# A graph layer on one core: selection blocks over all twelve steps, compared in pairs; a head from raw rows; a tail of one block

## The chip, the cores and the metric

One Trainium2 chip; the program runs on one of its cores. The metric is the device time of one execution in microseconds (us). Lower is better.

## The reference, cut to what matters

```python
src, dst = (edge_index[0], edge_index[1])            # 206250 edges, sorted by dst; 6250 nodes
w = jax.nn.silu(rbf @ We1 + be1) @ We2 + be2         # rbf: 206250 x 64, hidden size 128
m = w * (h[src] @ Wlin)
agg = jax.ops.segment_sum(m, dst, num_segments=h.shape[0])
out = jax.nn.silu(agg @ Wn1 + bn1) @ Wn2 + bn2
x = _layernorm(x + (h + out))                        # h is x
```

For each edge a weight vector is computed from its 64 features, multiplied with the transformed row of its source node, and summed over the edges of each destination node. A two-layer product over the sums, the doubled node row and a layer norm give the output. Everything is float32.

## The kernel before, in words

The edges are cut into 403 steps of 512 edges (four tiles of 128): 33 loops of 12 steps and a tail of 7. The nodes, padded to 6272, are 49 blocks of 128. `it` is the loop, `j` the step in it, `n = 12 it + j`.

**Head.** TensorE computes `x @ Wlin` for all nodes in 13 groups of up to four blocks (L536). ScalarE and VectorE copy the groups to `hl_y` in turn (L446, L702), and SyncE stores each to `hl_table` in DRAM (L341). When all 13 stores have landed, GpSimd starts to gather. ScalarE makes `hl_hi`, a rounded copy of `hl_y` (L455), and VectorE the rest `hl_lo = hl_y - hl_hi` (L746).

**A step.** GpSimd gathers the source rows of 512 edges into one of six slots of `hl_src` with four indirect DMAs (L407). It may run up to six steps ahead: a slot is free when VectorE's product that read it is done (`msg_ready`, counted in `rows_used`). TensorE computes the hidden layer two steps ahead (L560), ScalarE its silu (L463), TensorE the second product one step ahead (L547, L549). VectorE compares destination numbers to form `onehot` (L749), multiplies weights and gathered rows (`msg_sb`, L795), and TensorE sums the edges into a window of 32 nodes in two products: per tile (`window_parts`, L578, copied by ScalarE at L486) and over the four tiles (`window_sum`, L588, here called the fold product). VectorE adds the window to `aggT` one step later (`add_window`, L811).

**Selection instead of a gather.** In each loop the rows of step 11 (`PICK`) are not gathered. VectorE compares the 512 source numbers (`src_bc`) with the 128 node numbers of a block (`node_id`), for 49 blocks (L781), in a ring of 7, and TensorE multiplies `hl_hi` and `hl_lo` of the block with the result, adding all in `pick_ps` (L601, L603). So a loop has 44 gathers and 49 blocks. The blocks stand in steps 0 to 9 on VectorE (`pick_hots`, five a step, four in the last) and one step later on TensorE (`pick_blocks`), ahead of the fold product. ScalarE copies `pick_ps`, TensorE transposes it (L611), ScalarE places it in slot 5 of `hl_src` (L475). SyncE loads the numbers for the next loop when the last block is compared.

**Node parts.** In loops 11, 22 and 30, after step 3, the finished nodes get their second layer and norm (`part`). It is known from a flag whether every edge lies in its window and none comes late (`count_missed`, at the end of loop 0); if not, a second pass runs. After the tail the last nine blocks are done, behind both flag tests.

The order on each engine is as the code is written; engines meet at semaphores.

## Time and profile before

| | us |
|---|---|
| median of 3 runs (lowest to highest) | 1926.21 (1925.29 to 1928.33) |
| the profiled execution, its own time | 1926.98 |
| its span, first to last instruction | 1925.2 |

The span is what the rows below divide; 1.8 us of the profiled execution's time lie around it. The three runs differ by 0.16%.

### The profile page before, as it was taken

To read this page: it belongs to the slowest core of one execution; us is meant where nothing else is said; L and a number is where in the kernel's file an instruction comes from. 1 tells how busy PE (TensorE), PEld (TensorE's weight loads), DVE (VectorE), ACT (ScalarE), POOL (GpSimd) and SP (SyncE) were. 2 spreads that over 40 slices of the span, in tenths; PEclk is the share of its full clock that TensorE was granted. 3 is DMA by queue.
4 is the path that set the end of the run, shared out by engine and by line. 5 is a ranking of instruction groups with operands and counts; after the bars stand their busy time and mean duration, and the time that the engine had idled before them with its cause. 6 is when DMAs were issued, how large, how long until landed. Compare 5 with 4: busy or idle time off the path is not lost.

```text
span 1925.2 us, 40803 instructions
## 1 busy us (share of the span) xinstructions
PE 1798.5 (93%) x11882; PEld 1271.9 (66%) x12066; DVE 1530.7 (80%) x3016; ACT 445.2 (23%) x932; POOL 1412.5 (73%) x1489
## 2 busy tenths in 40 slices
PE   2979999999999989999999999989999999999995
PEld 2656666666666666666666666666676666666664
DVE  2888888888888878888888888878888888877883
ACT  2212222122222232222222222232221222222222
POOL 4777777777777777777777777776777777776773
PEclk7989999999999999999999999999999999999998
DMA  9423333233333233323333323333332332333231
GB/s 202 152 80 83 88 91 85 81 91 86 86 92 90 81 96 87 92 80 92 91 81 90 92 80 86 91 91 87 93 90 78 87 92 80 91 92 93 81 87 40
DMA packets 99965, 174.49 MB, mean 91 GB/s; under 512 B 46017, under 2 KB 59591, under 8 KB 99783
## 3 DMA queue, kind: packets, MB, share of 16 engines
q0 software_dynamic: 47360, 97.09, 19.2%
q1 hardware_dynamic: 47020, 73.38, 13.1%
q10 hardware_dynamic: 5531, 3.35, 0.9%
q8 instruction: 29, 0.48, 0.1%
q14 instruction: 25, 0.20, 0.0%
HBM read 167.28 MB, written 6.49 MB: 90 GB/s over the span
## 4 chain that ended last, share of the span: by engine, by line
PE 92%; issue 3%; ACT 2%; DVE 2%; DMA 1%; SPq 1%; DVEq 0%; ACTq 0%
PE pick_ps L601 24%; PE w_ps L549 20%; PE pick_ps L603 20%; PE h_ps L560 11%; PE part_ps L578 7%; PE w_ps L547 4%; PE agg_ps L588 3%; PE pick_ps L611 1%; ACT pick_sb L482 1%; DMA bn_sb<-in_bn 1%; PE h_ps L651 1%; DVE stats L824 0%; DVE hl_y L819 0%; PE h_ps L536 0%; PE w_ps L536 0%
## 5 line engine op out<-in xcount | busy, mean ns | idle before, releaser
L407 POOL DMA_INDIRECT hl_src<-hl_table,idx_sb x1480 | 1406.3, 950 | 486.3 <-issue 425.9
L781 DVE TENSOR_SCALAR hot_ring<-src_bc,node_id 128x513 fp32r<-128x513 int32 x1617 | 1088.7, 740 | 1.5 <-issue 0.3
L601 PE MATMUL pick_ps<-hot_ring,hl_hi 128*128 128x512 f32 x1617 | 719.7, 445 | 0.0
L603 PE MATMUL pick_ps<-hot_ring,hl_lo 128*128 128x512 f32 x1617 | 640.1, 396 | 0.0
L549 PE MATMUL w_ps<-We_sb,h_sb 128*128 128x128 f32 x3224 | 427.8, 276 | 32.8 <-issue 28.0
L601 PEld LDWEIGHTS pick_ps<-hot_ring,hl_hi 128*128 128x128 f32 x1617 | 305.0, 189 | 215.3 <-DVE hot_ring L781 174.7
L549 PEld LDWEIGHTS w_ps<-We_sb,h_sb 128*128 128x128 f32 x3224 | 430.3, 194 | 11.0
L486 ACT ACTIVATE part_sb<-part_ps 128x128 f32<-128x128 f32 x403 | 111.7, 277 | 1126.2 <-PE part_ps L578 1104.1
L603 PEld LDWEIGHTS pick_ps<-hot_ring,hl_lo 128*128 128x128 f32 x1617 | 307.8, 190 | 28.8
L795 DVE TENSOR_TENSOR msg_sb<-w_ps,hl_src 128x512 f32<-128x512 f32 x403 | 274.8, 682 | 52.1 <-ACT hl_src L475 46.2
L463 ACT ACTIVATE h_sb<-h_ps,be_sb 128x512 f32<-128x512 f32 x403 | 275.8, 685 | 168.7 <-PE h_ps L560 168.7
L811 DVE TENSOR_TENSOR aggT<-agg_ps,aggT 128x32 f32 x403 | 77.4, 192 | 266.8 <-PE agg_ps L588 258.2
L560 PE MATMUL h_ps<-rbf_sb,We_sb 64*128 64x512 f32 x806 | 232.3, 652 | 41.6 <-DMA bn_sb<-in_bn 31.2
L578 PE MATMUL part_ps<-msg_sb,onehot 128*32 128x128 f32 x3224 | 171.8, 283 | 12.3 <-issue 12.3
L588 PEld LDWEIGHTS agg_ps<-fold,part_sb 128*128 128x128 f32 x806 | 146.8, 189 | 30.7 <-ACT part_sb L486 1.5
L547 PEld LDWEIGHTS w_ps<-split_rows,ones 128*128 128x128 bf16 x403 | 38.9, 97 | 193.7 <-issue 187.8
L588 PE MATMUL agg_ps<-fold,part_sb 128*128 128x32 f32 x806 | 123.0, 234 | 0.8 <-ACT part_sb L486 0.8
L749 DVE TENSOR_TENSOR onehot<-const_ps,rel 128x128 f32<-128x128 f32 x403 | 113.8, 282 | 11.2 <-PE part_ps L578 10.2
L560 PEld LDWEIGHTS h_ps<-rbf_sb,We_sb 64*128 64x128 f32 x806 | 62.0, 187 | 83.3 <-issue 51.8
L578 PEld LDWEIGHTS part_ps<-msg_sb,onehot 128*32 128x32 f32 x3224 | 69.2, 107 | 31.8 <-issue 15.2
L547 PE MATMUL w_ps<-split_rows,ones 128*128 128x512 bf16 x222 | 86.6, 390 | 0.0
L482 ACT ACTIVATE pick_sb<-pick_ps 128x512 f32<-128x512 f32 x33 | 19.7, 597 | 78.7 <-PE pick_ps L603 78.7
(73 smaller groups left out, 249.4 us busy)
## 6 DMA issues: line engine op xcount, KB each, us to landing
rbf_sb<-in_rbfT SPq DMA_DIRECT2D x101, 512.0 KB, 3.5
hl_src<-hl_table,idx_sb POOLq DMA_INDIRECT x1480
src_bc<-picked_src SPq DMA_DIRECT2D x33, 171.0 KB
xT_sb<-in_xT SPq DMA_DIRECT2D x7, 448.0 KB, 5.8
hl_y<-in_x_rows SPq DMA_DIRECT2D x1, 3136.0 KB, 11.4
hl_table<-hl_y SPq DMA_DIRECT2D x12, 256.0 KB, 2.7
src_bc<-picked_src SPq DMA_DIRECT2D x33, 85.0 KB
idx_sb<-in_srcT SPq DMA_DIRECT2D x101, 8.0 KB
```

The lines of the kernel that those rows point to most:

```text
L407: pool.indirect_dma_start(hl_src[:, out_slot, t * H:(t + 1) * H], None, hl_table[:, :], bass.IndirectOffsetOnAxis(ap=slot_tile, axis=0)).t ...
L463: act.activation(h1_sb[:, j % 2, :], h1_ps[j % 2][:, :], ACT.Silu, bias=be1_sb[:, 0:1]).then_inc(silu_done, 1)
L547: pe.matmul(ps[:, 0:n * H], ones3[:, :], split_rows[:, k, 0:n * H], start=True, stop=False)
L549: last = pe.matmul(ps[:, t * H:(t + 1) * H], lhsT, rhs, start=False, stop=(t == n - 1))
L560: pe.matmul(h1_ps[i][:, :], We1_sb[i * K:(i + 1) * K, :], rbf_of(q + i), start=True, stop=True).then_inc(h1_ready, 1)
L578: last = pe.matmul(part_ps[t * WIN:(t + 1) * WIN, :], onehot[:, place, t * WIN:(t + 1) * WIN], msg_sb[:, place, t * H:(t + 1) * H], start= ...
L588: pe.matmul(agg_ps, part_sb[:, place, :], fold[:, :], start=True, stop=True)\
L601: pe.matmul(pick_ps[:, 0:PICK_COLS], hl_hi[:, b * H:(b + 1) * H], hot, start=(b == 0), stop=False)
L603: pe.matmul(pick_ps[:, 0:PICK_COLS], hl_lo[:, b * H:(b + 1) * H], hot, start=False, stop=(b == NBLK - 1)).then_inc(hot_used, 1)
L749: dve.tensor_tensor(out_ap.rearrange("p (t n) -> p t n", t=TILES), iota_ps[:, 0:width].unsqueeze(1).to_broadcast([P, TILES, width]), dst_c ...
L781: dve.tensor_scalar(hot_ring[:, b % RING, :], src_bc[:, :, 0:PICK_ROW], node_id[:, b:b + 1], None, ALU.is_equal).then_inc(hot_ready, 1)
L795: dve.tensor_tensor(msg_sb[:, place, :], w_ps[place][:, :], hl_src[:, j % SLOTS, :], ALU.mult).then_inc(msg_ready, 1)
```

## The change

The 49 blocks become 25 units: 24 pairs and one single block (`UNITS`). VectorE compares a pair with one `tensor_tensor` of 1024 columns instead of two `tensor_scalar` of 513, and the block's node numbers lie in PSUM (`node_id_ps`). Units stand in all twelve steps, two a step and three in one, made one step ahead of their product; batch 0 and batch 1 of a loop are made in steps 10 and 11 of the loop before it, from a second copy of the source numbers. The fold product comes in front of the units.

The rows of the first four steps (`raw`) are gathered from the input `x_rows` with indices that VectorE computes, and multiplied by `Wlin` afterwards: TensorE transposes them, ScalarE copies, TensorE multiplies, ScalarE places them in `hl_src`. Their 16 gathers wait only for the indices; the table's stores are waited for at step 4. `hl_hi` is made by groups, `hl_lo` in four pieces in steps 0 to 3. The clearing of `aggT` moves from GpSimd to VectorE. Weights are issued by ScalarE, ahead of its copies; the numbers of loop 0's selection are copied alone, those of the other loops after step 3.

Node parts stand in loops 11, 22, 31 and in the tail after step 3, with 15, 16, 14 and 3 blocks; one block is left after the last step. The tail is written twice behind the flag; in the common branch no further test stands between the last step and the last block.

```diff
-RING = 7
-BATCHES = 10
+PAIRS = 4
+RAW = 4
...
+    PARTS, GROUPS, done_blocks = [], [], 0
+    for it in (LOOPS // 3, 2 * LOOPS // 3, LOOPS - 2, LOOPS):
+        after = it * BODY + SPLIT_AT
+        blocks = (after * NPAD // NSUP - MARGIN) // P
+        first = len(GROUPS)
+        GROUPS += [(b, min(blocks, b + ROWS)) for b in range(done_blocks, blocks, ROWS)]
+        PARTS.append((it, first, len(GROUPS)))
+        assert blocks > done_blocks and TAIL > SPLIT_AT + 1
...
+    UNITS = [(b, min(NBLK, b + 2)) for b in range(0, NBLK, 2)]
+    NUNIT = len(UNITS)
+    assert (NUNIT - 1) % PAIRS == 0
+    BATCH = [range(NUNIT * i // BODY, NUNIT * (i + 1) // BODY) for i in range(BODY)]
+    BATCH_AT_0 = [range(NUNIT * i // (PICK - RAW), NUNIT * (i + 1) // (PICK - RAW)) for i in range(PICK - RAW)]
+    PIECES = [(NBLK * i // RAW * H, NBLK * (i + 1) // RAW * H) for i in range(RAW)]
...
+        node_id_ps = const_ps[:, WIDE + 2:WIDE + 2 + NBLK]
...
+        def units_at(it, j):
+
+            if j == BODY:
+                it, j = it + 1, 0
+            if isinstance(it, int) and it == 0 and j < PICK:
+                return (0, BATCH_AT_0[j - RAW]) if j >= RAW else None
+            if j == PICK:
+                it, j = it + 1, -1
+            if isinstance(it, int) and it >= LOOPS:
+                return None
+            return it, BATCH[j + 1]
+
...
+        def hot_place(unit):
+
+            return 2 * (unit % PAIRS) if unit < NUNIT - 1 else 2 * PAIRS
...
+        def run_end(eng, step, part, last_sum, second, passed=lambda: None):
+
+            def slow():
+                for j in range(TAIL):
+                    step(LOOPS, j)
+                last_sum()
+                if_missed(eng, second)
+                passed()
+                for n, (_, g0, g1) in enumerate(PARTS):
+                    part(n, g0, g1, None)
                 part(len(PARTS), *LAST_PART, None)
-            return early, rest
+
+            def fast():
+                for j in range(TAIL):
+                    step(LOOPS, j)
+                    if j == SPLIT_AT:
+                        part(len(PARTS) - 1, *PARTS[-1][1:], LOOPS * BODY + SPLIT_AT)
+                last_sum()
+                part(len(PARTS), *LAST_PART, NSUP)
+            if_late(eng, True, slow)
+            if_late(eng, False, fast)
 
...
+            sp.dma_start(idx_sb[:, 0, :], srcT[0, :, :]).then_inc(idx_loaded[0], 16)
...
+            sp.dma_start(dst_i[:, :], dstT).then_inc(dst_loaded, 16)
+            sp.dma_start(first_bc[:, :], first_dst.partition_broadcast(P)).then_inc(dst_loaded, 16)
+            sp.dma_start(rbf_sb[:, 0, :], rbfT[0, :, :]).then_inc(rbf_loaded[0], 16)
+            sp.dma_start(idx_sb[:, 1, :], srcT[1, :, :]).then_inc(idx_loaded[1], 16)
...
-            pool.memset(aggT[:, :], 0.0).then_inc(consts_made, 1)
-            pool.wait_ge(table_stored, 16 * NGRP)
+            pool.wait_ge(raw_idx_ready, 1)
...
+                if raw(it, j):
+                    for t in range(TILES):
+                        gather(raw_idx[:, 2, j * TILES + t:j * TILES + t + 1], j, t, gathered[j], x_table)
+                    return
                 if j % CHUNK == 0:
+                    pool.wait_ge(table_stored, 16 * NGRP)
                     pool.wait_ge(idx_loaded[slot], it * 16 + 16)
...
+                act.activation(hl_hi[:, cols], hl_y[:, cols], ACT.Copy).then_inc(hi_done, 1)
...
+                    act.dma_start(picked[1:LOOPS, :, :],
+                                  picks[1:LOOPS, PICK // CHUNK, :, col:col + PICK_TILES]).then_inc(picks_stored, 16)
...
+            def raw_turn(j):
+
+                pe.wait_ge(gathered[j], 16 * TILES)
+                if j:
+                    pe.wait_ge(raw_placed, j)
+                for t in range(TILES):
+                    last = pe.transpose(pick_ps[:, t * H:(t + 1) * H], hl_src[:, j, t * H:(t + 1) * H], ident[:, :])
+                last.then_inc(raw_turned, 1)
+
+            def raw_product(j):
+
+                pe.wait_ge(raw_copied, j + 1)
+                for t in range(TILES):
+                    last = pe.matmul(pick_ps[:, t * H:(t + 1) * H], pick_sb[:, t * P:(t + 1) * P], Wlin_sb[:, :],
+                                     start=True, stop=True)
+                last.then_inc(raw_ready, 1)
...
+                for u in units:
+                    pe.wait_ge(hot_ready, it * NUNIT + u + 1)
+                    for b in range(*UNITS[u]):
+                        hot = hot_ring[:, hot_place(u) + b % 2, :]
+                        pe.matmul(pick_ps[:, 0:PICK_COLS], hl_hi[:, b * H:(b + 1) * H], hot,
+                                  start=(b == 0), stop=False)
+                        last = pe.matmul(pick_ps[:, 0:PICK_COLS], hl_lo[:, b * H:(b + 1) * H], hot,
+                                         start=False, stop=(b == NBLK - 1))
...
-                if picking(it) and 1 <= j <= BATCHES:
-                    pick_blocks(it, j - 1)
+                if raw(it, j + 1):
+                    raw_turn(j + 1)
                 if not at_first(it, j, 1):
                     window_sum(nth(it, j) - 1, 1 - j % 2)
-                elif j == 0:
-                    pe.wait_ge(fold_ready, 1)
+                if units_at(it, j):
+                    pick_units(*units_at(it, j))
                 window_parts(it, j)
-                if picking(it) and j == BATCHES:
+                if raw(it, j + 1):
+                    raw_product(j + 1)
+                if picking(it) and j == PICK - 1:
...
+                for u in units:
+                    b0, b1 = UNITS[u]
+                    shape = [P, b1 - b0, PICK_COLS]
+                    if u in (0, BATCH[2][0]) or u == units[0]:
+                        dve.wait_ge(src_loaded[src_buf(u)], it * 16 + 16)
+                    if u == NUNIT - 1:
+                        if not at_first(it, 0, 1):
+                            dve.wait_ge(hot_used, it * NUNIT)
+                    elif not at_first(it, u, PAIRS):
+                        dve.wait_ge(hot_used, it * NUNIT + u - (PAIRS - 1 if u >= PAIRS else PAIRS))
+                    dve.tensor_tensor(hot_ring[:, hot_place(u):hot_place(u) + b1 - b0, :],
+                                      src_bc[:, src_buf(u), :].unsqueeze(1).to_broadcast(shape),
+                                      node_id_ps[:, b0:b1].unsqueeze(2).to_broadcast(shape),
                                       ALU.is_equal).then_inc(hot_ready, 1)
...
+                if raw(it, j):
+                    c0, c1 = PIECES[j]
+                    dve.wait_ge(hl_out_act, (NGRP + 1) // 2)
+                    dve.tensor_tensor(hl_lo[:, c0:c1], hl_y[:, c0:c1], hl_hi[:, c0:c1],
+                                      ALU.subtract).then_inc(split_done, 1)
                 if not at_first(it, j, 1):
                     add_window(n - 1)
-                if picking(it) and j < BATCHES:
-                    pick_hots(it, j)
+                if units_at(it, j + 1):
```

Three places in the order of instructions. On GpSimd, at the start of the program, before (L398 clears `aggT`, L407 gathers):

```order
L397 IOTA node_i 128x49
L398 MEMSET aggT 128x6399
L407 DMA hl_src<-hl_table,idx_sb 128x128 [waits table_stored,idx_loaded0]
L407 DMA hl_src<-hl_table,idx_sb 128x128 x15
L407 DMA hl_src<-hl_table,idx_sb 128x128 [waits idx_loaded1]
```

and now (L458 is the gather):

```order
L447 IOTA node_i 128x49
L458 DMA hl_src<-in_x_rows,raw_idx 128x128 [waits raw_idx_ready]
L458 DMA hl_src<-in_x_rows,raw_idx 128x128 x15
L458 DMA hl_src<-hl_table,idx_sb 128x128 [waits idx_loaded1,table_stored]
L458 DMA hl_src<-hl_table,idx_sb 128x128 x7
```

The wait for the table moved behind sixteen gathers.

On TensorE, in a loop, from the last block of a step's selection to the first of the next, before (L588 the fold product, L578 the window's parts, L547 and L549 the second product, L601 and L603 a block):

```order
L601 MATMUL pick_ps<-hot_ring,hl_hi 128x512 [waits hot_ready]
L603 MATMUL pick_ps<-hot_ring,hl_lo 128x512
L588 MATMUL agg_ps<-fold,part_sb 128x32 [waits added,part_copied]
L578 MATMUL part_ps<-msg_sb,onehot 32x128 [waits part_copied,msg_ready,onehot_ready]
L578 MATMUL part_ps<-msg_sb,onehot 32x128 x3
L564 REGISTER_ALU
L547 MATMUL w_ps<-split_rows,ones 128x512 [waits msg_ready,silu_done]
L549 MATMUL w_ps<-We_sb,h_sb 128x128 x4
```

and now, from the window's parts on (L662; L631 and L633 the second product, L672 the fold product, L704 and L706 a block):

```order
L662 MATMUL part_ps<-msg_sb,onehot 32x128 [waits part_copied,msg_ready,onehot_ready]
L662 MATMUL part_ps<-msg_sb,onehot 32x128 x3
L648 REGISTER_ALU
L631 MATMUL w_ps<-split_rows,ones 128x512 [waits msg_ready,silu_done]
L633 MATMUL w_ps<-We_sb,h_sb 128x128 x4
L672 MATMUL agg_ps<-fold,part_sb 128x32 [waits added,part_copied]
L701 REGISTER_ALU
L704 MATMUL pick_ps<-hot_ring,hl_hi 128x512 [waits hot_ready]
L706 MATMUL pick_ps<-hot_ring,hl_lo 128x512
L704 MATMUL pick_ps<-hot_ring,hl_hi 128x512
L706 MATMUL pick_ps<-hot_ring,hl_lo 128x512
```

The fold product moved in front of the blocks, and one wait serves two of them.

On TensorE, the end of the program, now (L759 and L631 to L633 are a node part):

```order
L672 MATMUL agg_ps<-fold,part_sb 128x32 [waits added,part_copied]
L759 MATMUL h_ps<-aggT,Wn_sb 128x128 [waits y_ready,silu_done,added]
L631 MATMUL h_ps<-split_rows,ones 128x128 [waits h2_ready]
L633 MATMUL h_ps<-Wn_sb,h2T 128x128
L331 UNCONDITIONAL_BRANCH
```

Before, two flag tests and the wait for `pass2_done` stood between the last fold product and a part of nine blocks; now the part of one block follows at once.

## Rows read from the trace of the kernel before

**Rows 1.** The page's first part: busy time of each engine.

```profile
PE 1798.5 (93%) x11882; PEld 1271.9 (66%) x12066; DVE 1530.7 (80%) x3016; ACT 445.2 (23%) x932; POOL 1412.5 (73%) x1489
```

**Rows 2.** Gathers of L407 (whole run, two stretches): ns min/median/max, first to last start.

```profile
L407 POOL DMA_INDIRECT hl_src<-hl_table,idx_sb x1480: 938/944/6420, 30.7 to 1898.5; - x185
...
L407 POOL DMA_INDIRECT hl_src<-hl_table,idx_sb x361: 940/944/953, 199.7 to 649.2; - x181
...
L407 POOL DMA_INDIRECT hl_src<-hl_table,idx_sb x9: 940/944/947, 32.1 to 42.1; - x9
```

**Rows 3.** One loop: length; busy PE, PEld, DVE, ACT, POOL; PEclk, DMA share, GB/s.

```profile
388.42:442.26 53.84, 52.37 (x349) 37.07 (x355) 44.38 (x85) 12.08 (x27) 40.74 (x44) 1.00 0.32 87
```

**Rows 4.** Timeline of TensorE, an even and an odd step of a loop: start, length.

```profile
904.90 0.40 PE L601 MATMUL pick_ps<-hot_ring,hl_hi 128*128 128x512 f32 x1
...
906.75 0.30 PE L588 MATMUL agg_ps<-fold,part_sb 128*128 128x32 f32 x2
...
907.34 0.39 PE L547 MATMUL w_ps<-split_rows,ones 128*128 128x512 bf16 x1
...
910.06 0.51 PE L601 MATMUL pick_ps<-hot_ring,hl_hi 128*128 128x512 f32 x1
...
910.72 0.50 PE L601 MATMUL pick_ps<-hot_ring,hl_hi 128*128 128x512 f32 x1
...
911.91 1.13 PE L560 MATMUL h_ps<-rbf_sb,We_sb 64*128 64x512 f32 x4
```

**Rows 5.** Timeline of VectorE in the same stretch.

```profile
902.18 3.36 DVE L781 TENSOR_SCALAR hot_ring<-src_bc,node_id 128x513 fp32r<-128x513 int32 x5
905.47 0.28 DVE L749 TENSOR_TENSOR onehot<-const_ps,rel 128x128 f32<-128x128 f32 x1
905.66 0.68 DVE L795 TENSOR_TENSOR msg_sb<-w_ps,hl_src 128x512 f32<-128x512 f32 x1
```

**Rows 6.** Timeline of all engines at the subtraction of L746.

```profile
48.80 6.69 DVE L746 TENSOR_TENSOR hl_lo<-hl_y,hl_hi 128x6272 fp32r<-128x6272 f32 x1
...
49.89 6.42 POOL L407 DMA_INDIRECT hl_src<-hl_table,idx_sb  x1 [0.30 <-issue]
```

**Rows 7.** Timeline of GpSimd at the count of missed edges.

```profile
109.03 1.33 POOL L407 DMA_INDIRECT hl_src<-hl_table,idx_sb  x1 [0.30 <-issue]
110.67 1.58 POOL L407 DMA_INDIRECT hl_src<-hl_table,idx_sb  x1 [0.30 <-issue]
```

**Rows 8.** Head: the chain's first transfer, and SyncE's issues of the table's stores.

```profile
0.75 3.92 DMA Wlin_sb<-in_Wlin
...
7.45 11.50 SPq L341 DMA_DIRECT2D hl_table<-hl_y  x13
```

**Rows 9.** List of DMA issues: the table's stores, KB, median us to landing.

```profile
hl_table<-hl_y SPq DMA_DIRECT2D x12, 256.0 KB, 2.7
...
hl_table<-hl_y SPq DMA_DIRECT2D x1, 64.0 KB, 7.6
```

**Rows 10.** Groups of ScalarE: its rounded copy; busy us, mean ns, idle before.

```profile
L455 ACT ACTIVATE hl_hi<-hl_y 128x6272 fp32r<-128x6272 f32 x1 | 5.4, 5431 | 1.3 <-issue 1.3
```

**Rows 11.** Timeline of all engines from the last gather to the end.

```profile
1898.50 0.95 POOL L407 DMA_INDIRECT hl_src<-hl_table,idx_sb  x1 [0.31 <-issue]
...
1904.28 0.19 DVE L811 TENSOR_TENSOR aggT<-agg_ps,aggT 128x32 f32 x1 [1.59 <-PE agg_ps L588]
...
1912.40 0.74 PE L651 MATMUL h_ps<-aggT,Wn_sb 128*128 128x128 f32 x2 [0.42 <-ACT h2T L495]
...
1913.18 0.37 ACT L495 ACTIVATE h2T<-h_ps,bn_sb 128x128 f32<-128x128 f32 x1 [0.25 <-PE h_ps L651]
...
1918.81 0.26 DVE L819 SCALAR_TENSOR_TENSOR hl_y<-hl_y,h_ps 128x128 f32<-128x128 f32 x1
...
1920.55 1.12 DVE L842 TENSOR_SCALAR hl_y<-hl_y,rstd,shift 128x128 f32<-128x128 f32 x4
...
1922.61 0.34 ACTq L509 DMA_DIRECT2D out<-hl_y  x1
```

324 lines of the change are left out of this document (168 added, 156 removed).

## Prediction

> **What bounds the kernel now.** The engines' shares come first: TensorE is busy 93% of the span, VectorE 80%, GpSimd 73% [rows 1]. From these alone one would take TensorE for the bound. The instructions of one line correct it. The 1480 gathers are short (0.94 us), but they start at a fixed beat: 361 of them between 199.7 and 649.2 us, so 449.5 / 360 = 1.2486 us from start to start, and 9 of them between 32.1 and 42.1, so 10.0 / 8 = 1.25, at a time when the loops had not begun [rows 2]. The 0.3 us between two gathers is not counted as busy, and no engine ends it. With 1.2486 the 1479 beats from the first start to the last are 1846.7 us; the trace has 1898.5 - 30.7 = 1867.8 [rows 2]. So GpSimd stood still for 21.1 us in all, behind a start at 30.7, and after its last gather 1925.2 - 1898.5 = 26.7 us follow. These three are what the beat leaves to be gained: 30.7 + 21.1 + 26.7.
>
> One loop is second: it takes 53.84 us [rows 3], and its 44 gathers need 44 x 1.2486 = 54.9. GpSimd loses 1.1 us a loop against the others and lives on a lead of up to six steps, which it regains in each node part. So loop and gathers are almost in balance, and a faster loop alone gains little.
>
> What holds the loop at 53.84 is third. In an even step four blocks take 906.75 - 904.90 = 1.85 us, 0.46 each [rows 4]. In the odd step behind it, 911.91 - 907.34 = 4.57 long, the last three of five come 0.66 apart (910.06, 910.72). That is VectorE's speed: five comparisons in 3.36, 0.67 each [rows 5]. So TensorE waits 0.2 three times in each odd step.
>
> **The change, part by part.** *Pairs.* Two instructions of VectorE that read one operand from PSUM and one from SBUF, as the pair comparison does, took 0.28 us for 128 columns and 0.68 for 512 [rows 5]: 1.04 ns a column. A pair of 1024 is then 0.68 + 512 x 0.00104 = 1.21 us, against two at 0.67. VectorE's loop is 24 x 1.21 + 0.68 = 29.8 of comparisons in place of 49 x 0.67 = 32.9; the other work stays. Integer input and repeated operands of this length are in no row together; I bound the price by 1.21 and, for half speed, 2.4 (rivals).
>
> *Spreading, fold product in front.* Blocks made a step ahead no longer keep TensorE waiting in the five odd steps: 3 x (0.66 - 0.46) = 0.6 each, 3.0 a loop. The fold product no longer covers the copy ahead of the turn of `pick_ps`; by its length, 907.34 - 906.75 with the parts included, that is 0.3 back. TensorE's loop becomes 53.8 - 3.0 + 0.3 = 51.1, under the 54.9 of the gathers. If every wait stayed it would be 53.8, still under. So for every loop the gathers decide, whatever TensorE gains: no sum over the loops enters. GpSimd's instructions in a loop are the same 44; `src_bc` has two loads per loop as before, and SyncE's waits for comparisons come steps ahead of their use.
>
> *Raw head.* The first index load now leads SyncE's queue. The first transfer of the program landed 3.92 us after its issue at 0.75 [rows 8], the median store after 2.7 [rows 9]: the indices land between 3.5 and 4.7; three small instructions on VectorE add some 0.5 (each near the 0.28 of 128 columns less 112 x 0.00104). First gather at 4.3, bounds 3.5 and 8 (indices behind other traffic), instead of 30.7.
>
> *Gate.* Sixteen gathers end at 4.3 + 20.0 = 24.3; then GpSimd waits for the 13 stores. The last issue ended at 7.45 + 11.50 = 18.95 [rows 8], and the last store landed after 7.6, the others after 2.7 [rows 9]: between 21.5 and 26.5. ScalarE now rounds by groups between its copies, 5.4 us in all [rows 10], of which half lie in the gaps TensorE leaves it; on the other side index, feature and destination loads go ahead of the stores. I take a wait of 1.5, bounds 0 and 8.
>
> *Ports.* While VectorE subtracted two SBUF operands for 6.69 us, a gather took 6.42 instead of 0.94 [rows 6]: 5.5 lost, 0.82 per us. The four pieces add up to the same columns and stand in steps 0 to 3, where GpSimd gathers: 5.5 again, and 1.0 for the difference `rel`, an instruction of the same kind, part of which falls into the gate (bounds 0 and 8). The Trainium skill (SBUF — State Buffer, section "Who interferes with whom") reports a probe in which a `tensor_tensor` did not stall a DMA whose descriptors GpSimd writes, though it also says that one with two SBUF inputs holds up a GpSimd instruction that reads SBUF. By the probe the sum would be 6.5 lower, near 1870; the row shows the stall, and the measurement decides. The count of missed edges stays: (1.33 - 0.94) + (1.58 - 0.94) = 1.0 [rows 7]. The clearing of `aggT` has no SBUF operand to read; no row shows it on VectorE, bounds 0 and 5 (it would lie ahead of the gate, which then is shorter). I take 0.
>
> *Ring.* Of the 21.1 lost, 5.5 and 1.0 are rowed; the rest, 14.6, is `rel` and the ring standing full at node parts. With a loop at 51.1 the others gain 3.8 us a loop and have used up the lead before loop 11; a part of 16 blocks then costs no more than GpSimd's six free steps (6 x 5.0). What is left is loop 0, where the blocks are crowded into seven steps and the count follows: I take 2, bounds 0 and 13.
>
> *Tail.* Up to the last window sum nothing changes: 1904.28 + 0.19 - 1898.50 = 6.0 [rows 11]. Then one block: first product 0.74, silu 0.37, second product about 0.9 (the same 0.74 and a bias row), from the sum to the scaling 1920.55 - 1918.81 = 1.74, the scaling 0.35, the store to the end 1925.2 - 1922.61 = 2.6, six hand-overs 0.3: 7.0. The tail is 13.0 instead of 26.7. The part of three blocks in the tail lies beside the last three steps' gathers, 15 us; without that cover it would cost some 6. Bounds 12 and 19.
>
> **Sum.** 4.3 + 1846.7 + (1.5 + 5.5 + 1.0 + 1.0 + 2.0) + 13.0 = 1875.0 of span. With 1.8 around the span the profiled execution would be 1876.8 (1926.98 now); the median of the runs lies 0.8 lower: **1876**. Low ends add up to 3.5 + 1846.7 + 1.0 + 12 = 1863.2, so 1863; high ends do not all meet.
>
> **Rivals.**
> 1. *The pair comparison shuts the gathers out*, as the subtraction did, since it is the same kind of instruction with a long operand from SBUF. 0.82 x 29.8 = 24 us a loop, 33 loops: near 2680, slower. It decides from 50 / (33 x 25) = 0.06 us per comparison on. Against it: 403 products and 403 `onehot` with one PSUM and one SBUF operand left the beat alone; between 199.7 and 649.2 no gather took over 0.953 [rows 2]. Their SBUF operand is the second, the pair's the first. 4%.
> 2. *The comparison costs double* (2.4 us). VectorE's loop is 24 x 2.4 + 1.3 and 12 x 1.0 of other work (0.28 + 0.68 and a little [rows 5]), 71 us against 54.9: 33 x 16 = 530 more, near 2400. It passes the gathers from (54.9 - 13) / 24 = 1.75 us a pair on. 2%.
> 3. *The loop gains nothing* because new waits replace the old ones (the fold product now waits right behind the copy of the parts; the turn waits longer). The ring then fills at parts as now: 11 more than the 2 counted, 1887. 9%.
> 4. *The raw head does not bring its start*: stores land late behind the loads put ahead of them, the gate costs 10 to 15 more: 1886 to 1891. 9%.
> 5. *TensorE is the bound*, as its 93% say: 33 x 2.7 = 89 off, with head and tail 1926 - 89 - 26 - 14, near 1797. It needs a beat of 51.1 / 44 = 1.16, which no stretch shows. 2%.
> 6. *It does what it says and GpSimd is not stalled by the pieces*, 1870: inside the range. 5%.
>
> The forecast itself (1863 to 1885) has 69%. Range 1863 to 1892, which takes in rivals 3, 4 and 6. Runs differ by 0.16% and I count 0.2%, about 4 us, as what a measurement can tell from no change. Faster by more: 0.93 (the forecast and rivals 3 to 6, less 0.01); within 0.2%: 0.01; slower: 0.06 (rivals 1 and 2).
>
> **What would show it.** The gathers' beat at 1.25 in every loop; the first gather near 4, the 17th behind a wait for a store of the table; four gathers long by 1 to 1.5 us in steps 0 to 3; a loop at 54.9; VectorE's products waiting for gathers, not for TensorE; pairs at 1.21; no wait of TensorE for `hot_ring`; and 13 us behind the last gather. A beat over 1.26, a loop over 55, or a gather waiting for `msg_sb` in parts would prove it wrong.

## The result, and where the time went

| | before | after |
|---|---|---|
| median of the runs, us | 1926.03 (4 runs, 1925.29 to 1928.33) | 1892.92 (4 runs, 1890.41 to 1893.49) |
| ratio after to before, 95% interval | | 0.9824 (0.9807 to 0.9841) |
| span of the profiled execution, us | 1925.2 | 1888.6 |
| first gather starts | 30.7 | 4.0 |
| GpSimd's losses over 1479 beats of 1.2486 | 21.1 | 22.9 |
| from the start of the last gather to the end | 26.7 | 15.0 |

The kernel is 1.8% faster, and the forecast of 1876 (1863 to 1892) was missed on the slow side by 17 us, by 1 us beyond the range. The profiled execution took 1890.41; the other three runs lie 2.4 to 3.1 us above it.

The engines' shares and two groups of instructions of the kernel after:

```profile
PE 1746.0 (92%) x11915; PEld 1256.1 (67%) x12117; DVE 1407.6 (75%) x2238; ACT 451.5 (24%) x954; POOL 1411.1 (75%) x1488
```

```profile
L898 DVE TENSOR_TENSOR hot_ring<-src_bc,const_ps 128x1024 fp32r<-128x1024 int32 x792 | 930.7, 1217 | 2.4 <-issue 0.3
L916 DVE TENSOR_TENSOR msg_sb<-w_ps,hl_src 128x512 f32<-128x512 f32 x403 | 276.2, 685 | 209.0 <-DMA hl_src<-hl_table,idx_sb 173.0 <-ACT hl_src L549 28.6 <-issue 4.6
```

Beside [rows 1], VectorE's share fell from 80% to 75%; a pair costs 1217 ns (1.21 was forecast), and VectorE's products now wait 173.0 us for gathered rows. In the kernel before it was 4.4:

```profile
L795 DVE TENSOR_TENSOR msg_sb<-w_ps,hl_src 128x512 f32<-128x512 f32 x403 | 274.8, 682 | 52.1 <-ACT hl_src L475 46.2 <-DMA hl_src<-hl_table,idx_sb 4.4 <-PE w_ps L549 1.1
```

The gathers from 199.3 to 648.8, against [rows 2]:

```profile
L458 POOL DMA_INDIRECT hl_src<-hl_table,idx_sb x361: 940/944/956, 199.3 to 648.8; - x181
```

The beat is the same: (648.8 - 199.3) / 360 = 1.2486. VectorE's products of one step come 51.5 us apart from loop to loop in loops 2 to 6, while the other engines make up for a late start, and 54.9 in the loops before the part of loop 11, where the gathers are the later. So the middle of the kernel is as forecast, and the miss lies at its two ends. GpSimd's timeline, start and length, with the idle time before in brackets (against [rows 6, 7]):

```profile
3.99 1.10 POOL L458 DMA_INDIRECT hl_src<-in_x_rows,raw_idx  x1 [2.50 <-DVE raw_idx L807]
...
20.72 8.65 POOL L458 DMA_INDIRECT hl_src<-in_x_rows,raw_idx  x1 [0.30 <-issue]
29.67 0.94 POOL L458 DMA_INDIRECT hl_src<-in_x_rows,raw_idx  x1 [0.30 <-issue]
...
32.17 1.58 POOL L458 DMA_INDIRECT hl_src<-hl_table,idx_sb  x1 [0.31 <-issue]
36.55 1.75 POOL L458 DMA_INDIRECT hl_src<-hl_table,idx_sb  x1 [0.30 <-issue]
...
98.54 1.62 POOL L458 DMA_INDIRECT hl_src<-hl_table,idx_sb  x1 [0.30 <-issue]
100.46 2.27 POOL L458 DMA_INDIRECT hl_src<-hl_table,idx_sb  x1 [0.30 <-issue]
103.03 0.94 POOL L458 DMA_INDIRECT hl_src<-hl_table,idx_sb  x1 [0.30 <-issue]
110.51 0.94 POOL L458 DMA_INDIRECT hl_src<-hl_table,idx_sb  x1 [6.54 <-DVE msg_sb L916]
```

Each start less the one before, less 1.2486, is a loss: 7.7 at the gather of 20.72; 3.3 at the four pieces of `hl_lo`; 2.0 at the count; 9.3 where gathers stood still, 9.0 of it waiting for `msg_sb` (6.23 at 110.51). The rest is 0.6. All fall before 140 us. VectorE at the same places:

```profile
21.48 5.39 DVE L851 MEMSET aggT<- 128x6399 f32 x1 [1.28 <-issue]
26.79 1.77 DVE L853 TENSOR_TENSOR rel<-dst_i,first_bc 128x1612 f32<-128x1612 int32 x1
31.18 1.75 DVE L921 TENSOR_TENSOR hl_lo<-hl_y,hl_hi 128x1536 fp32r<-128x1536 f32 x1
...
67.65 0.69 DVE L916 TENSOR_TENSOR msg_sb<-w_ps,hl_src 128x512 f32<-128x512 f32 x1 [8.69 <-DMA hl_src<-hl_table,idx_sb]
109.07 0.69 DVE L916 TENSOR_TENSOR msg_sb<-w_ps,hl_src 128x512 f32<-128x512 f32 x1
```

The long gather ends at 29.37, behind the fill and `rel`. At 67.65 VectorE had waited 8.69 us for rows of step 6 whose gathers were issued at 44.50 to 49.18. By stages of 5 us (columns as in [rows 3]), the DMA engines were overfull there (a share over 1.00: the times of their packets add up to more than the engines have) and from 50 us on moved little:

```profile
45.00:50.00 5.00, 4.77 (x25) 3.31 (x23) 5.00 (x9) 0.69 (x1) 4.08 (x4) 1.00 1.68 122
50.00:55.00 5.00, 4.84 (x34) 3.98 (x34) 5.00 (x6) 0.85 (x2) 3.78 (x5) 1.00 1.66 34
55.00:60.00 5.00, 5.00 (x34) 3.35 (x33) 3.96 (x6) 0.96 (x2) 3.78 (x5) 1.00 1.26 40
60.00:65.00 5.00, 1.40 (x7) 0.81 (x5) 0.00 (x0) 0.00 (x0) 3.78 (x5) 0.88 0.93 53
65.00:70.00 5.00, 1.23 (x11) 1.11 (x13) 2.20 (x4) 0.84 (x2) 3.78 (x5) 0.50 0.79 144
```

The wait reaches TensorE too: busy for 1.40 of 5 us from 60 on, it is granted the lower of its two levels (0.50, 1.2 GHz) from 65 to 70.

ScalarE issued the copy of `picked_src` for 32 loops at 44.36. In the list of DMA queues from 40 to 70 us its queue has 4112 packets for 0.07 MB (4096 are the runs of 16 bytes) and half of all engines' time; the table's stores from 8 to 24 us are below it, against [rows 9]:

```profile
q10 hardware_dynamic: 4112, 0.07, 49.9%
```

```profile
hl_table<-hl_y SPq DMA_DIRECT2D x12, 256.0 KB, 8.5
...
hl_table<-hl_y SPq DMA_DIRECT2D x1, 64.0 KB, 9.1
```

Last the tail, all engines, against [rows 11]:

```profile
1873.58 0.96 POOL L458 DMA_INDIRECT hl_src<-hl_table,idx_sb  x1 [0.30 <-issue]
...
1876.30 1.28 ACT L530 ACT_TABLE_LOAD   x1 [1.05 <-DVE hl_y L968]
1877.59 0.69 ACT L530 ACTIVATE h_sb<-h_ps,be_sb 128x512 f32<-128x512 f32 x1
...
1882.35 0.19 DVE L937 TENSOR_TENSOR aggT<-agg_ps,aggT 128x32 f32 x1 [1.09 <-PE agg_ps L672]
1886.66 0.34 ACTq L594 DMA_DIRECT2D out<-hl_y  x1
```

The part of three blocks leaves ScalarE with another function's table; the last silu comes at 1877.59, and the last add starts 8.8 us after the last gather starts.

### The profile page after: what moved, and what is told of

Its sections match the earlier page's. It is cut to its first block, busy times and chain, and to the rows that moved or that the text cites. A ratio compares the mean times of both kernels' runs of the same rounds, so it can differ in the third digit from the quotient of the medians.

```text
span 1888.6 us, 38817 instructions
## 1 busy us (share of the span) xinstructions
PE 1746.0 (92%) x11915; PEld 1256.1 (67%) x12117; DVE 1407.6 (75%) x2238; ACT 451.5 (24%) x954; POOL 1411.1 (75%) x1488
## 4 chain that ended last, share of the span: by engine, by line
PE 89%; issue 5%; ACT 2%; DVE 2%; DMA 0%; ACTq 0%; DVEq 0%
PE pick_ps L704 22%; PE w_ps L633 21%; PE pick_ps L706 20%; PE h_ps L644 11%; PE part_ps L662 7%; PE w_ps L631 3%; PE agg_ps L672 3%; PE pick_ps L715 1%; ACT pick_sb L559 1%; PE h_ps L759 1%; DVE stats L950 1%; ACT hl_y L588 0%; DMA bias<-in_bn 0%; DVE hl_y L945 0%; ACT hl_hi L518 0%
## 5 line engine op out<-in xcount | busy, mean ns | idle before, releaser
L458 POOL DMA_INDIRECT hl_src<-hl_table,idx_sb x1464 | 1386.9, 947 | 455.8 <-issue 436.7
L898 DVE TENSOR_TENSOR hot_ring<-src_bc,const_ps 128x1024 fp32r<-128x1024 int32 (+1 forms) x825 | 950.4, 1196 | 2.4 <-issue 0.3
L704 PE MATMUL pick_ps<-hot_ring,hl_hi 128*128 128x512 f32 x1617 | 673.2, 416 | 0.2 <-DVE hot_ring L898 0.2
L706 PE MATMUL pick_ps<-hot_ring,hl_lo 128*128 128x512 f32 x1617 | 636.0, 393 | 0.0
L633 PE MATMUL w_ps<-We_sb,h_sb 128*128 128x128 f32 x3224 | 429.9, 277 | 32.1 <-issue 27.8
L633 PEld LDWEIGHTS w_ps<-We_sb,h_sb 128*128 128x128 f32 x3224 | 432.6, 195 | 11.2
L916 DVE TENSOR_TENSOR msg_sb<-w_ps,hl_src 128x512 f32<-128x512 f32 x403 | 276.2, 685 | 209.0 <-DMA hl_src<-hl_table,idx_sb 173.0
L704 PEld LDWEIGHTS pick_ps<-hot_ring,hl_hi 128*128 128x128 f32 x1617 | 306.2, 189 | 60.8 <-DVE hot_ring L898 9.4
L706 PEld LDWEIGHTS pick_ps<-hot_ring,hl_lo 128*128 128x128 f32 x1617 | 305.7, 189 | 52.4
L644 PE MATMUL h_ps<-rbf_sb,We_sb 64*128 64x512 f32 x806 | 231.8, 650 | 17.4 <-DVE hl_y L945 9.3
L662 PE MATMUL part_ps<-msg_sb,onehot 128*32 128x128 f32 x3224 | 171.9, 284 | 52.0 <-issue 50.3
L662 PEld LDWEIGHTS part_ps<-msg_sb,onehot 128*32 128x32 f32 x3224 | 65.7, 108 | 197.0 <-issue 195.5
L631 PEld LDWEIGHTS w_ps<-split_rows,ones 128*128 128x128 bf16 x403 | 39.1, 97 | 194.0 <-issue 187.3
L672 PE MATMUL agg_ps<-fold,part_sb 128*128 128x32 f32 x806 | 124.4, 237 | 0.8 <-ACT part_sb L563 0.8
L672 PEld LDWEIGHTS agg_ps<-fold,part_sb 128*128 128x128 f32 x806 | 123.3, 193 | 1.3 <-ACT part_sb L563 1.3
L631 PE MATMUL w_ps<-split_rows,ones 128*128 128x512 bf16 x204 | 80.5, 394 | 2.8 <-ACT h_sb L530 2.8
```

What stands on the lines that cost most here:

```text
L458: pool.indirect_dma_start(hl_src[:, out_slot, t * H:(t + 1) * H], None, table[:, :], bass.IndirectOffsetOnAxis(ap=slot_tile, axis=0)).then ...
L631: pe.matmul(ps[:, 0:n * H], ones3[:, :], split_rows[:, k, 0:n * H], start=True, stop=False)
L633: last = pe.matmul(ps[:, t * H:(t + 1) * H], lhsT, rhs, start=False, stop=(t == n - 1))
L644: pe.matmul(h1_ps[i][:, :], We1_sb[i * K:(i + 1) * K, :], rbf_of(q + i), start=True, stop=True).then_inc(h1_ready, 1)
L662: last = pe.matmul(part_ps[t * WIN:(t + 1) * WIN, :], onehot[:, place, t * WIN:(t + 1) * WIN], msg_sb[:, place, t * H:(t + 1) * H], start= ...
L672: pe.matmul(agg_ps, part_sb[:, place, :], fold[:, :], start=True, stop=True)\
```

## Experiments

Every ratio is to the kernel before, run in between on the same chip; the kernel after has 0.9824. "Lost" is GpSimd's loss over the beat of 1.2486, 22.9 in the kernel after; in spread_count and loop_undone_single, run on another chip, the beat itself is 1.2506 and 1.2508, which adds 3 us to it. Where an expectation speaks of a turn (one loop) of 53.84 us it means the stretch of [rows 3]; a loop that the gathers pace is 44 x 1.2486 = 54.9.

### The head: what held the gather of 20.72

**clear_psum**, aggT's zeros from numbers in PSUM:

```diff
-dve.memset(aggT[:, :], 0.0)
+dve.tensor_scalar(aggT[...], iota_ps..., 0.0, None, ALU.mult)
```

> Only the source of the clearing changes: VectorE writes aggT's zeros from numbers in PSUM (times 0) at the same place, so it no longer has both ends on SBUF. Theory 1 (the fill holds the 14th gather, and that is what the head loses): the gather that took 8.65 us falls to at most 2.8 us (only rel is left in it), the first gather from hl_table starts at about 26.5 instead of 32.17, and the time falls by 5 to 6 us to about 1887. Theory 2 (the table is the next limit close behind: its last store was issued at 21.95 and took 9.1 us, so it landed at about 31.1): the 14th gather is short, but the first table gather starts at 31.1 to 31.8 and the time is 1891 to 1893, no change. Theory 3 (the fill is not what held the gather): it still takes about 8 us.

1891.24, ratio 0.9812 (0.9796 to 0.9828). Theory 2: none of the 16 first gathers is long (it could not tell the fill from `rel`, which now stood behind a second piece), and GpSimd waits for the table instead:

```profile
23.34 0.94 POOL L458 DMA_INDIRECT hl_src<-in_x_rows,raw_idx  x1 [0.30 <-issue]
30.94 0.94 POOL L458 DMA_INDIRECT hl_src<-hl_table,idx_sb  x1 [6.66 <-DMA hl_table<-hl_y]
```

**head_order**, the same, and the loads in another order:

```diff
 act.dma_start(Wlin_sb...)
+act.dma_start(bias3[:, k, :], ...)
-sp.dma_start(dst_i...); sp.dma_start(first_bc...)
 # the stores of hl_table
+sp.dma_start(dst_i...); sp.dma_start(first_bc...)
```

> The clearing from PSUM as in the first run, and beside it the bias loads go ahead of the weights on ScalarE's queue and the loads of dst_i and first_bc (1.0 MB) behind the table's stores. Theory 1 (gains in the head reach the end): the table lands 4 to 6 us earlier, the first gather from it starts at 26 to 28.5 instead of 32.17, and the time falls by 4 to 6 us to about 1888. Theory 2 (the first turn's work is the limit behind the head, and the ring gives the gain back): the first table gather is earlier by 4 to 6 us, the stalls between 60 and 120 us grow by as much, and the time is 1890 to 1893. Theory 3 (the DMA engines carry the same bytes, so the table lands no earlier): the first table gather stays at 31 to 32.

1886.89, ratio 0.9805 (0.9782 to 0.9828). The first table gather starts at 27.78, 4.4 earlier than in the kernel after and 3.2 earlier than in clear_psum, which differs in the order of the loads alone; the last gather starts 4.6 earlier. The ring still loses 7.5. In the trace the gain reaches the end, in the ratio it is too small to be told from the kernel after.

**fill_early_table**, that order of loads with the plain fill:

> The order of loads of head_order, with the fill of aggT left as in the changed kernel (no PSUM). Theory 1 (two limits side by side: the fill holds the 14th gather to about 29, and the table lands at about 27.5 with this order): the 14th gather takes 7 to 9 us, the first table gather starts at 31 to 33 as in the changed kernel, and the time is 1891 to 1894, so that neither the fill nor the loads give anything without the other. Rival (the fill no longer holds the gather because it now runs at another time): the first table gather at 27 to 29 and the time as head_order's, 1887.

1894.31, ratio 0.9803 (0.9777 to 0.9829). Theory 1 fell: beside the fill (first fence, VectorE) the gathers ran as always (second, GpSimd).

```profile
20.80 5.39 DVE L851 MEMSET aggT<- 128x6399 f32 x1 [1.28 <-issue]
...
32.27 1.84 DVE L853 TENSOR_TENSOR rel<-dst_i,first_bc 128x1612 f32<-128x1612 int32 x1 [6.08 <-DMA first_bc<-in_first_dst]
```

```profile
20.76 0.94 POOL L458 DMA_INDIRECT hl_src<-in_x_rows,raw_idx  x1 [0.31 <-issue]
22.01 0.95 POOL L458 DMA_INDIRECT hl_src<-in_x_rows,raw_idx  x1 [0.30 <-issue]
23.26 0.95 POOL L458 DMA_INDIRECT hl_src<-in_x_rows,raw_idx  x1 [0.30 <-issue]
28.43 0.94 POOL L458 DMA_INDIRECT hl_src<-hl_table,idx_sb  x1 [4.22 <-DMA hl_table<-hl_y]
```

The gate is where the rival put it (27 to 29), though for another reason than its own. Here `rel` could not start before 32.27, its data being late; in the kernel after the data had landed by 20 us. A new theory: `rel` holds the gather, from the moment it could be given out. Two kernels test it. **fill_waited**:

```diff
 dve.memset(aggT[:, :], 0.0).then_inc(agg_cleared, 1)
+dve.wait_ge(agg_cleared, 1)
 link(dve.tensor_tensor(rel...))
-dve.wait_ge(agg_cleared, 1)
```

> The changed kernel with one line moved: VectorE waits for its own fill of aggT to end before rel, which stands behind it, is given out; the fill keeps its place and length. In fill_early_table the fill held no gather (0.94 to 0.95 us each beside it), and there rel could not yet be given out, since its data had not landed. Theory A (rel, with both inputs in SBUF, holds the gathers from the moment its waits are met, while the instruction ahead of it still runs): gathers beside the fill take 0.94 to 0.96 us, the 16 raw gathers are done by 24.5, the first table gather starts when the table has landed, at 30.5 to 31.5, and the time stays at 1890 to 1894. Theory B (the fill itself holds them): the gather that starts before the fill still takes 8 to 8.7 us.

1897.02, ratio 0.9815 (0.9782 to 0.9848). The gathers of 20.85, 22.10 and 23.35 take 0.94 each beside a fill from 21.64 to 27.03: Theory A. The table gate follows at 31.30, so the time does not gain. **fill_split**:

```diff
-dve.memset(aggT[:, :], 0.0)
+dve.memset(aggT[:, 0:NPAD], 0.0)
+dve.memset(aggT[:, NPAD:], 0.0)
```

> The changed kernel with the fill of aggT in two instructions, 6272 columns and then 127, and rel behind the second; no wait is added. Theory A (only the instruction that stands next behind the running one can hold a gather ahead of its start): beside the long fill the gathers take 0.94 to 0.96 us, and only what starts beside the short fill and rel is held, for 2.7 us at most. Theory B (the fill holds them): 8 to 8.7 us for one gather, as before. Theory C (rel holds from further back in VectorE's queue): also about 8 us here, but 0.95 in fill_waited.

1893.21, ratio 0.9795 (0.9767 to 0.9824). Theory A again, and C is out. VectorE, then GpSimd:

```profile
21.84 5.29 DVE L851 MEMSET aggT<- 128x6272 f32 x1 [1.25 <-issue]
27.10 0.16 DVE L852 MEMSET aggT<- 128x127 f32 x1
27.19 1.76 DVE L854 TENSOR_TENSOR rel<-dst_i,first_bc 128x1612 f32<-128x1612 int32 x1
```

```profile
21.70 0.94 POOL L458 DMA_INDIRECT hl_src<-in_x_rows,raw_idx  x1 [0.30 <-issue]
22.95 0.94 POOL L458 DMA_INDIRECT hl_src<-in_x_rows,raw_idx  x1 [0.30 <-issue]
31.45 1.43 POOL L458 DMA_INDIRECT hl_src<-hl_table,idx_sb  x1 [7.56 <-DMA hl_table<-hl_y]
```

### The first loop: what filled the ring

**picks_per_loop**:

```diff
-if raw(it, j) and j == RAW - 1:                  # once, loops 1 to 32
-    act.dma_start(picked[1:LOOPS, :, :], ...)
+if raw(it, j) and j == RAW - 1 or j == PICK and not (... it >= LOOPS - 2):
+    at = slice(1, 2) if j < PICK else bass.ds(it + 2, 1)
+    act.dma_start(picked[at, :, :], ...)
...                                              # SyncE waits for one copy per loop
```

> The copy of picked_src for 32 turns (4096 runs of 16 bytes, issued at 44.36) is cut into one copy of 128 runs for each turn. Theory 1 (the tiny runs jam the DMA engines, and the jam makes the gathered rows of step 6 late): VectorE's wait of 8.69 us at 58.96 falls below 1 us, msg of step 12 comes 8 us earlier than 109.07, the ring's losses in the first turn fall from 9.3 to about 2 us and the time falls by 7 to 8 us, to about 1885. Rival (the loads of rbf and idx and the gathers themselves make it late, or the first turn is bound by its own TensorE and VectorE work): the wait stays at 6 to 9 us, or it goes and the ring's loss stays, and the time is 1891 to 1893.

1882.50, ratio 0.9767 (0.9751 to 0.9784). Theory 1, with more than its gain: lost 13.8, and no gather waits 0.3 or more for `msg_sb`. VectorE's products of steps 6 and 12, which stood at 67.65 and 109.07:

```profile
56.71 0.69 DVE L918 TENSOR_TENSOR msg_sb<-w_ps,hl_src 128x512 f32<-128x512 f32 x1
...
97.23 0.69 DVE L918 TENSOR_TENSOR msg_sb<-w_ps,hl_src 128x512 f32<-128x512 f32 x1
```

All 13 traces with the whole copy among the gathers have a wait of VectorE for rows at this place, of 3.2 to 17.4 us; the three with the copy cut up (this one, head_and_picks, spread_count) have 0.6 at most. So the wait belongs to the copy, and its size varies: no_mid_part, which is the kernel after up to the tail, waited 12.50 and lost 12.7 in the ring instead of 9.3.

**count_later**:

```diff
-if at_first(it, j, BODY) and j == BODY - 1:
+if isinstance(it, int) and it == PARTS[0][0] and j == 0:
```

> The count of missed edges (9.6 us of VectorE at the end of the first turn) is done after the first step of turn 11 instead. Theory 1 (the ring filled because the count stood in front of msg of step 12): that msg comes at about 99.3 instead of 109.07, the stalls of 6.23 and 1.20 us at 103 and 114 go, nothing stalls at turn 11 beyond the 2.0 us that the count itself holds the gathers, and the time falls by about 7 us to 1885.5. Rival (the first turn is late as a whole, so the next message is late as well and the ring stays full): the stall moves by a step or two, and the time falls by less than 2 us, 1891 to 1893.

1891.80, ratio 0.9807 (0.9789 to 0.9825): the rival's time, but neither theory as it stood. The waits of 6.23 and 1.20 are gone, as Theory 1 had it. In loop 11, where the count now meets a part of the output, two of 2.7 and 2.6 come. And in this execution VectorE waited longer for rows, of step 5:

```profile
67.02 0.69 DVE L916 TENSOR_TENSOR msg_sb<-w_ps,hl_src 128x512 f32<-128x512 f32 x1 [13.02 <-DMA hl_src<-hl_table,idx_sb]
```

Behind it gathers wait 2.0, 1.5 and 1.4 us between 70 and 91, ahead of the count's old place at 99. Lost 24.9. What the count alone costs, this run does not tell.

**head_and_picks** puts head_order and picks_per_loop together, with two pieces of `hl_lo` ahead of step 0, a part of the clearing earlier, and the `rbf` loads of the next chunks behind the table:

> The two things that helped put together, and two pieces of hl_lo moved: bias loads first, dst_i and first_bc behind the table's stores and rbf of the next chunks behind the whole table, the clearing from PSUM (24 of its windows where VectorE waited at 5.3 to 8.9), two pieces of hl_lo in the time in which the gathers wait for the table, and the copy of picked_src by turns. Theory 1 (losses of the gathers add up, and the first turn has room once the jam is gone): the first table gather starts at 27 to 28.5, the losses over the beat are about 8 us (3 at the table, 2 in the last two pieces, 2 in the count) against 22.9, and the time is 1873 to 1877. Rival (the first turn's own work on TensorE and VectorE is the limit): the ring's waits between 60 and 120 us come back with 4 to 8 us, and the time is 1879 to 1884.

1885.90, ratio 0.9762 (0.9746 to 0.9779), no better than picks_per_loop. The rival, somewhat beyond its figures (8.6 lost in the ring): with `first_bc` behind the table, VectorE's first product moved from 28.80 (picks_per_loop) to 33.27, the gathers stayed ahead, and the ring was full behind the count again:

```profile
96.86 0.94 POOL L460 DMA_INDIRECT hl_src<-hl_table,idx_sb  x1 [0.30 <-issue]
104.33 0.94 POOL L460 DMA_INDIRECT hl_src<-hl_table,idx_sb  x1 [6.53 <-DVE msg_sb L936]
```

**spread_count** adds one thing:

```diff
-if at_first(it, j, BODY) and j == BODY - 1:
-    count_missed()
+if isinstance(it, int) and it == 1:       # loop 1 written out
+    count_piece(j)                        # one of the twelve instructions
```

> The kernel of head_and_picks, with the count of missed edges cut into its twelve instructions, one behind each step of the second turn instead of all behind the last step of the first. Theory 1 (what filled the ring in head_and_picks is the count's 9.6 us in front of msg of step 12): the stalls of 6.22, 1.83 and 0.59 us between 96 and 132 us go, the losses over the beat fall from 17.5 to about 9 us, and the span falls by 8 us to 1876, the time to about 1877. Rival (TensorE, late from the head, is what fills the ring, and has 1.3 us of room in a turn): stalls of 4 us and more come back in the second or third turn, and the time is 1882 to 1886.

1880.15, ratio 0.9725 (0.9708 to 0.9741): Theory 1 for the ring, whose waits are gone. Lost 13.7 instead of 9: 3 by the slower beat of this chip, 1.2 more at the table than in head_and_picks, which lets the gathers go at 29.09, and 0.8 more beside the count's pieces. It is faster than the kernel before by 2.7%, and than the kernel after by 1.0% (0.9725 / 0.9824).

### The loop

**loop_as_before** undoes the loop's part:

```diff
-dve.tensor_tensor(hot_ring[two blocks], src_bc..., node_id_ps..., ALU.is_equal)
+for b in range(b0, b1):
+    dve.tensor_scalar(hot_ring[one block], src_bc..., node_id[:, b:b + 1], None, ALU.is_equal)
-window_sum(...); pick_units(...)          # twelve batches
+pick_units(...); window_sum(...)          # ten batches
```

> The changed kernel with its head and tail, and the loop's part undone: comparisons of one block each with the node's number in SBUF, in ten steps of a turn, and the fold product behind the selection's products. Theory 1 (gathers set the loop's pace, so the loop's part can only take away the waits for a full ring, about 11 us in the kernel before): the turn of 53.84 us stays, stalls of some us each come back at a few places after the first turn, and the time is 1893 to 1905. Rival (VectorE's work in a turn counts, 49 comparisons at 0.67 us against 24 at 1.13 and one of 0.6 us, some 5 us in a turn): the turn takes 56 us or more and the time is above 1960.

1998.52, ratio 1.0351 (1.0333 to 1.0368). The rival's time, but not its cause: one comparison of 512 columns took 487 ns, not 0.67 us. Of the 340 gathers between 200 and 650 us 104 took over 1.0 us, up to 1.31, and a loop takes some 58 us. **loop_undone_odd** uses 513 columns, as before:

> The loop's part undone again, now with comparisons of 513 columns (three rows of 171) as the kernel before had them; loop_as_before had 512, which took 0.487 us instead of 0.740 and lengthened gathers by 0.3 us each. Theory 1 (an even number of columns lets VectorE run faster and hold a gather; an odd one doesn't): gathers stay at 0.94 us, the steady turn at 53.84 us, the waits for a full ring come back with about 10 us over the loop, and the time is 1893 to 1905; the loop's part of the change is then worth 0 to 12 us. Rival (one operand in SBUF on each side is enough to hold the gathers here): about 1998, as loop_as_before.

2003.54, ratio 1.0368 (1.0351 to 1.0385). The comparisons of the two kernels:

```profile
L899 DVE TENSOR_SCALAR hot_ring<-src_bc,node_id 128x512 fp32r<-128x512 int32 x1617 | 681.3, 487 | 2.5 <-issue 0.6
```

```profile
L907 DVE TENSOR_SCALAR hot_ring<-src_bc,node_id 128x513 fp32r<-128x513 int32 x1617 | 1088.6, 740 | 1.4
```

And a gather of 200 to 650 us in the one, then in the other (ns min/median/max):

```profile
L459 POOL DMA_INDIRECT hl_src<-hl_table,idx_sb x340: 940/944/1307, 200.2 to 649.0; - x170
```

```profile
L466 POOL DMA_INDIRECT hl_src<-hl_table,idx_sb x353: 941/947/957, 199.1 to 649.8; - x177
```

The odd width frees the gathers, as Theory 1 had it, but its time was wrong: the loop now takes 56.3 us, and each part of the output costs 14 more. The suspicion was that TensorE waits for pairs handed over only when both are made. **loop_undone_single** hands over each block, and its batches are of 4 or 5 blocks instead of 4 or 6; it tests both together:

```diff
-UNITS = [(b, min(NBLK, b + 2)) for b in range(0, NBLK, 2)]; PAIRS = 4
+UNITS = [(b, b + 1) for b in range(NBLK)]; PAIRS = 8
```

> The loop's part undone as loop_undone_odd did it, but each comparison handed to TensorE by itself and the ten steps with 4 or 5 blocks each, as in the kernel before; loop_undone_odd handed them over in pairs, 6 and 4 blocks by turns, and its turn took 56.3 us against 44 beats of 1.2486, 54.9 us. Theory 1 (handing over in pairs is what made the turn long, and the kernel before's arrangement keeps up with the gathers): turns of 54.9 us with about 10 us of waits for a full ring over the whole loop, 1893 to 1905 if the kernel before takes 1926. Theory 2 (comparisons of 0.74 us in ten steps, with the fold behind the products, are too long for the turn whatever the hand-over, and the kernel before hid it by its 25 us later start): turns of 55.5 us or more and 1930 to 2000.

1915.75, ratio 0.9911 (0.9893 to 0.9929); at 1926 that is 1909, near Theory 1. Its loop takes 53.6 us, close to the kernel before's 53.84. Lost 44.8: 22.4 in the ring before 150 us (9.3 in the kernel after), 6 later. So the loop's part is worth 0.87%, some 17 us. The traces place it: 13 us in the crowded first loops, 6 later, mostly at parts of the output, and 5 behind the last gather (20.3 to the end, for 15.0). That is more than 17, as the traced execution (1917.68) lies above its median and that of the kernel after below; and the first loops' share varies with the copy's wait.

**ids_in_sbuf** keeps the pairs, with the node numbers in SBUF:

```diff
-node_id_ps = const_ps[:, WIDE + 2:WIDE + 2 + NBLK]
+node_id_ps = sb("node_id", [P, NBLK], F32)[:, :]
```

> The changed kernel with the node numbers of the paired comparison in SBUF instead of PSUM, so that both of its inputs lie in SBUF; nothing else differs. Theory 1 (an instruction of VectorE with both inputs in SBUF holds a gather until it has ended, as rel and hl_lo did): gathers of the loop take up to 4 us instead of 0.94 beside a group of three or four comparisons, a turn takes 54 us and up to 28 us more, and the time is 2400 to 2830. Rival (what holds the gathers in the head are fills and large pieces alone): the turn stays at 53.84 and the time at 1893.

2207.2 in a single execution, 14% above the kernel before. The pair takes 1224 ns (1217 from PSUM), but gathers take up to 1994:

```profile
L458 POOL DMA_INDIRECT hl_src<-hl_table,idx_sb x303: 940/944/1994, 199.3 to 648.2; - x152
```

The mechanism is Theory 1's, at a smaller price: a loop takes some 65 us, so 10 are lost beside 30 of comparisons, 0.34 per us, where the expectation and rival 1 of the prediction had 0.82.

**fewer_gathers** leaves out a quarter of the rows from loop 1 on:

```diff
-return TILES
+return TILES if isinstance(it, int) and it == 0 else TILES - 1
```

> The changed kernel, but from the second turn on each step leaves out the gather of its first tile, so 33 gathers in a turn instead of 44 (those rows are old data). Theory 1 (gathers set the pace and TensorE, busy 52.50 of 53.84 us, is right behind): the turn falls to 52.5 to 53 us, no more, and the time by 25 to 45 us, to 1850 to 1868. Rival (TensorE's busy time is counted too long in the trace and it has room): a turn of 42 to 50 us and a time of 1510 to 1770.

1847.87, ratio 0.9559 (0.9539 to 0.9578). VectorE's product of the same step, one loop apart:

```profile
425.56 0.69 DVE L922 TENSOR_TENSOR msg_sb<-w_ps,hl_src 128x512 f32<-128x512 f32 x1 [1.66 <-ACT hl_src L555]
...
477.09 0.69 DVE L922 TENSOR_TENSOR msg_sb<-w_ps,hl_src 128x512 f32<-128x512 f32 x1 [1.66 <-ACT hl_src L555]
```

51.5 us a loop, as in the kernel after where the gathers do not pace it: a quarter fewer gathers buys 3.4 us, and then TensorE's chain is the bound (busy 51.20 of 51.53), as in Theory 1, which had 52.5 to 53. Over 32 loops that would be 109 us; but each of the three parts of the output inside the loops makes its loop some 15 us longer (631.67 to 697.80 for 51.5). In the kernel after the gathers go on through a part without a wait; here TensorE paces, and the parts count, so 64 us are left. The kernel gains 2.6%, some 51 us; the other 13 stay open.

### The tail

**no_mid_part**:

```diff
-for it in (LOOPS // 3, 2 * LOOPS // 3, LOOPS - 2, LOOPS):
+for it in (LOOPS // 3, 2 * LOOPS // 3, LOOPS - 2):
```

> The output's part of three blocks in the middle of the last seven steps is left to the end, so that four blocks stand behind the last add instead of one. Theory 1 (the part in the middle holds up steps 4 to 6 by about 3 us, as much as it saves): the last add comes about 5.6 us behind the start of the last gather instead of 8.8, the chain behind it takes 8.5 to 9.5 us instead of 6.2, and the time is within 2 us of 1893. Rival (the part costs nothing in the middle, because the last gathers are what steps 4 to 6 wait for): the last add stays 8 to 9 us behind the last gather and the end comes 3 us later, 1896.

1896.42, ratio 0.9815 (0.9799 to 0.9832): no difference that the ratio tells. Theory 1 for the place of the last add, though not for the chain behind it. In the trace, the last add comes 1883.11 - 1877.35 = 5.8 us behind the last gather's start, and 11.6 us follow it, against 8.8 and 6.1. The part costs 3.0 in the middle and saves 5.5 at the end.

## Why the prediction missed, step by step

- **Beat, first gather, pairs, loop: right.** 1.2486; 3.99 for 4.3; 1.217 for 1.21; TensorE's own loop, where gathers do not pace it, 51.5 for 51.1 (loops 2 to 6, and fewer_gathers). Rival 1 did not happen, and ids_in_sbuf shows that the operand in PSUM is why; rival 3 did not, since no gather waits at a part; rival 5 stayed out.
- **The steps that failed, ring and gate.** *Ring*, "I take 2", measured 9.3. The step left out a transfer that the change moves: the copy of `picked_src`, issued at 17.67 before and now at 44.36, into the gathers. Its cost was never worked out. Cut up, it gives 8.7 us back in the profiled span (1888.6 to 1879.9) and 0.6% in the ratio, and the ring's waits are gone with the count where it was (picks_per_loop). The 9.3 is one execution's: the copy's wait varies from run to run.
- *Gate and `rel`*, 1.5 + 1.0, measured 7.7, and it has two causes that hide each other. The stores were taken to land between 21.5 and 26.5; the table lets the gathers go at 31 (clear_psum, fill_waited, fill_split), 3.2 us of it by the order of the loads (head_order). `rel` holds the gather of 20.72 to 29.37 from behind the fill. With `rel` out of the way the table stays: the first table gather moves from 32.17 to between 30.94 and 31.45 with the loads as they are. So rival 4's place was right; where the table alone decides, the gate loses 6.4 to 7.3, about 5 more than the 1.5 and not its 10 to 15 more. The 1.0 for `rel` passed over a row of the kernel before, GpSimd's and VectorE's:

```profile
45.99 3.59 POOL L407 DMA_INDIRECT hl_src<-hl_table,idx_sb  x1 [0.30 <-issue]
46.95 1.82 DVE L740 TENSOR_TENSOR rel<-dst_i,first_bc 128x1612 f32<-128x1612 int32 x1
```

With the usual 0.94 this gather would have ended at 46.93, ahead of `rel`; it was held all the same and lost 2.65.

- *Fill*: taken as 0 and is 0 by itself (fill_early_table, fill_waited). The fill stood beside the long gather in the trace, but the instruction behind it was the one that held it.
- *Pieces of `hl_lo`*, 5.5, measured 3.3, since the gather held ends some 0.8 us behind the piece and had started 0.7 to 1.0 us inside it. *Count*, 1.0, measured 2.0.
- *Tail*, 13.0, measured 15.0: up to the end of the last add 9.0 for 6.0 (the part of three blocks was not covered by the last gathers, a table load of 1.28 included; without it 5.9, no_mid_part), behind it 6.1 for 7.0.
- The losses add 11.9 to the sum, the tail 2.0, the start -0.3, and the median, 2.5 above the profiled run instead of 0.8 below it, 3.3: 16.9 us together.

The Trainium skill (SBUF — State Buffer, section "Who interferes with whom") says that issue order decides who blocks whom, and that VectorE's two-port mode shuts GpSimd out. The traces here differ from the first: the gather of 20.72 started 6 us ahead of `rel` and was held by it. The 512 columns at 487 ns beside lengthened gathers fit the second. Of its probe, by which a `tensor_tensor` does not stall such a DMA, ids_in_sbuf shows the opposite: 1994 ns instead of 956.
